# A two-layer recurrent block on eight cores: the FFN output block ahead of the layer-1 block in TensorE's loop

### What does this kernel compute?

```python
# layer 0, per batch element: x is [2048, 1024]
xn = layernorm(x)
s  = recurrence0(xn) @ output_w.T                 # 64 states, the scan is over tokens
h  = gelu(xn @ ternary(W1).T + b1)                # 4096 hidden
g  = silu(h @ ternary(W2).T + b2)
x  = x + s * g
# layer 1
xn = layernorm(x)
dt = clip(softplus(bitlinear(xn, W_dt)), 0.001, 1)   # bitlinear: int8-like xn, ternary W
b  = clip(bitlinear(xn, W_x[:D]), -5, 5); c = clip(bitlinear(xn, W_x[D:]), -5, 5)
alpha  = exp(dt * A)                              # A = -softplus(A_log)
prefix = cumprod(alpha); h = prefix * cumsum(dt * b / shift(prefix))   # over tokens
y  = h * tanh(c)
x  = x + y * silu(xn @ (ternary(weight) * scale).T)
```

### What does the change do?

In each piece c of the three loops, the call of `ffn2(g, c)` is moved ahead of `l1(g - 1, c)` in TensorE's program. The waits in front of each, the PSUM banks, and the programs of the other engines stay as they are.

```diff
                 for c in range(DC):
                     if c >= 2:
                         omm(g, c - 2, 6 + c % 2)
+                    ffn2(g, c)
                     l1(g - 1, c)
-                    ffn2(g, c)
                 omm(g, 6, 6)
                 omm(g, 7, 7)
```

### What does the profiler show before the change?

How to read it: one execution, slowest core, us unless ns; L and a number is a source line. 1 busy time by engine, 2 the same in 40 slices (tenths; PEclk the granted TensorE clock), 3 DMA queues, 4 the chain that set the end, 5 groups by cost and what they waited for, 6 DMA issues and landing times.

```text
span 1174.3 us, 11940 instructions; the slowest of 8 cores (1166.0 to 1174.3 us)
## 1 busy us (share of the span) xinstructions
PE 853.3 (73%) x3978; PEld 389.7 (33%) x3978; DVE 708.2 (60%) x1200; ACT 645.6 (55%) x823; POOL 64.9 (6%) x102
## 2 busy tenths in 40 slices
PE   3215666888557767778688799998879999637860
PEld 3212222333224333333234344443434444333320
DVE  2647866833327425767763128887312888846995
ACT  1338986855436645564646554555654455374552
POOL 0000000000020000000120000111000011100000
PEclk9999888999968888989889899998989999758795
DMA  4896047877647544564540001223000122300121
GB/s 124 281 334 191 0 140 194 252 248 231 189 140 227 162 159 127 123 146 135 116 109 18 0 1 27 45 51 74 19 1 1 28 41 50 71 1 8 20 25 20
DMA packets 32907, 121.32 MB, mean 103 GB/s; under 512 B 4496, under 2 KB 4752, under 8 KB 31568
## 3 DMA queue, kind: packets, MB, share of 16 engines
q1 hardware_dynamic: 21680, 76.52, 20.9%
q0 software_dynamic: 10016, 27.27, 12.2%
q10 hardware_dynamic: 1152, 16.78, 4.4%
HBM read 102.73 MB, written 17.83 MB: 103 GB/s over the span
## 4 chain that ended last, share of the span: by engine, by line
PE 33%; issue 22%; DVE 16%; DMA 16%; ACT 11%; POOL 1%; SPq 0%; DVEq 0%; ACTq 0%; POOLq 0%
PE ps L306 14%; PE ps L342 12%; DMA stage<-w2p 8%; DMA xtile<-x 4%; PE ps L316 2%; ACT stage L814 2%; DMA stage<-l1p 2%; DMA outT<-xring 1%; DVE l1q L570 1%; DVE l_c L606 1%; ACT L839 1%; DVE l_c L641 1%; PE ps L375 1%; DVE absc L574 1%; DVE l_ha L632 1%
## 5 line engine op out<-in xcount | busy, mean ns | idle before, releaser
L342 PE MATMUL ps<-xslot,l1q 128*128 128x512 bf16 x1024 | 249.4, 406 | 38.0 <-ACT l_gt L940 19.2
L306 PE MATMUL ps<-xslot,w1q 128*128 128x512 bf16 x1024 | 260.3, 412 | 23.0 <-DVE w1q L564 19.3
L316 PE MATMUL ps<-hq,w2q 128*128 128x512 bf16 x768 | 169.7, 379 | 0.0
L342 PEld LDWEIGHTS ps<-xslot,l1q 128*128 128x128 fp8e4 x1024 | 103.5, 103 | 178.5 <-issue 77.9
L306 PEld LDWEIGHTS ps<-xslot,w1q 128*128 128x128 fp8e4 x1024 | 103.7, 105 | 157.9 <-issue 70.7
L820 ACT ACTIVATE hq<-ps,vp 128x512 bf16<-128x512 f32 x128 | 87.4, 689 | 120.8 <-PE ps L306 120.2
L316 PEld LDWEIGHTS ps<-hq,w2q 128*128 128x128 fp8e4 x768 | 75.1, 98 | 90.6
L814 ACT ACTIVATE stage<-stage,scl 128x1024 int32<-128x1024 f32 x64 | 72.0, 1143 | 45.8 <-DMA stage<-w2p 32.9
L574 DVE TENSOR_REDUCE absc<-stage 128x1 f32<-128x1024 f32 x56 | 67.6, 1212 | 45.9 <-DMA stage<-l1p 32.3
L931 ACT ACTIVATE l_al<-l_al 128x512 f32<-128x512 f32 x32 | 20.2, 631 | 122.7 <-DVE l_al L613 122.7
L601 DVE SCALAR_TENSOR_TENSOR l_z<-ps,scl,rhorow 128x512 f32<-128x512 f32 x32 | 23.8, 745 | 88.2 <-PE ps L342 87.0
(11 more groups left out here) (137 smaller groups left out, 1275.5 us busy)
## 6 DMA issues: line engine op xcount, KB each, us to landing
stage<-w2p SPq DMA_DIRECT2D x64, 512.0 KB, 4.8
stage<-l1p SPq DMA_DIRECT2D x64, 512.0 KB, 4.7
w1f<-w1p ACTq DMA_DIRECT2D x8, 2048.0 KB, 12.7
xtile<-x SPq DMA_DIRECT2D x16, 512.0 KB, 14.6
xring<-xT POOLq DMA_DIRECT2D x32, 256.0 KB, 3.8
outT<-xring POOLq DMA_DIRECT2D x32, 256.0 KB, 3.7
outT<-l_c POOLq DMA_DIRECT2D x32, 256.0 KB, 4.9
xnspill<-xslot POOLq DMA_DIRECT2D x1, 1024.0 KB, 4.3
```

The costliest lines, as they stand in the source:

```text
L306: m = e.matmul(bank(b), w1q[p][:, c * 128:(c + 1) * 128], X[g][:, c, :], start=(c == 0), stop=(c == DC - 1))
L316: m = e.matmul(bank(b), w2q[j][:, c * 128:(c + 1) * 128], hq[j][:], start=(j == 0), stop=(j == J - 1))
L342: m = e.matmul(bank(w), l1q[4 * c + w][:, d * 128:(d + 1) * 128], src[:, d, :], start=(d == 0), stop=(d == DC - 1))
```

### How fast was the old version?

| | us |
|---|---|
| median of the runs | 1182.42 |
| the profiled execution's own time | 1176.11 |
| its span on the slowest core | 1174.3 |
| TensorE matmul busy | 853.3 (73%) |
| VectorE busy | 708.2 (60%) |
| ScalarE busy | 645.6 (55%) |
| TensorE's matmuls at `ffn2` (L316), 768 | 169.7 |
| TensorE's matmuls at `l1` (L342), 1024 | 249.4 |
| TensorE idle ahead of `omm` (L324), 32 | 59.1 |

### Faster or slower?

Change in run time: +13.3%.

The kernel takes 1339.51 us after the change (median of three runs, 1336.87 to 1340.11) against 1182.42 before: 13.3% slower, ratio 1.1331 with a 95% interval of 1.1302 to 1.136. In some executions the cores of one die run at a lower granted clock and the kernel takes 1 to 7% longer; such executions are left out of what follows (three of the kernel with the silu moved, 1203.72 to 1261.24 us, and one of each kernel with half the FFN block, 1286.31 and 1243.63 us).

A forecast was written before the change was run, and what follows sets the result against it. The prediction took a cycle between TensorE, VectorE and ScalarE to bound the loops; 97 us (loops 2 and 3) + 36 (loop 1) + 10 (slower restart) = 143 us more than before gave 1325 us, range 1296 to 1350.

The forecast's parts named there:

- a cycle of waits: Loops, between TensorE, VectorE and ScalarE: the FFN block joins the cycle, making it 21.6 us or more instead of 14.80.
- The FFN block is exposed in full: Loops 2 and 3: the FFN block is exposed about 7 times per loop, 48 us each loop, 97 us for both.
- six pieces of 6 us each: Loop 1: the first two pieces hide the FFN block in idle time, six others lose 6 us each, 36 us.
- the slow restart: Loops 2 and 3: TensorE runs slower after longer idle, about half of 1.7 us in 12 pieces, 10 us more.
- The 1.7 us: Slowdown behind idle, from 24 matmuls taking 7.00 us in loop 1 against 5.30 in loop 2.
- The rival of the prediction: Loops: the silu does not hang on its own piece's layer-1 block; old cycle stays, about 1182 us; same time, chance 0.02.

### Why was the prediction right, and which term was too small?

The forecast was 1325 us with a range of 1296 to 1350; the kernel took 1339.51, against 1182.42 before.

**The main cause is a cycle of waits, and it is shown.** A piece is one of the eight rounds of a loop. ScalarE does the silu of FFN block c-1 behind the exponentials of layer-1 block c, TensorE's one-matmul product waits for that silu, and in the changed order the next FFN block and then the next layer-1 block stand behind the product. So from the third on every piece is the sum of four things that used to overlap in part: 9.0 us from the first 24 layer-1 matmuls to the silu's end, 0.7 to the end of the product, 9.5 for the FFN block and 5.2 for the next 24 matmuls, 24.4 us in the second loop where it was 14.80. Before, the FFN block ran within those 9 us. The loss is 157.1 us, and TensorE's idle time ahead of the product went from 59.1 to 206.2 us. With TensorE's order left as changed and only the silu moved ahead of the exponentials, the kernel took 1183.9 us, ratio 1.0043 to the kernel before on the same chip, and TensorE's idle time for the silu fell from 206.2 to 49.3 us. So the new order does the harm only together with the silu's place behind the layer-1 chain: with both the kernel loses 157.1 us, with the new order and an early silu 0.4%. The FFN block also waits for that silu itself, because its PSUM bank (the buffer that its matmuls write) is the one the silu reads; which of the two waits holds it was not separated, and both end with the same instruction.

The Trainium skill, "TensorE: Matmul & The Clock Gate", section "Step-by-step: what each phase is for", says that TensorE's matmuls stay in program order and only weight loads may be pulled ahead. The trace agrees: during the 7.42 us of idle ahead of the product no matmul of the next layer-1 block starts, though the PSUM bank of its first 8 had been read out by VectorE at 751.3 us, some 4 us before that idle began.

**The FFN block is exposed in full: right.** The prediction took 48 us for each of loops 2 and 3, seven times the 6.9 us of a block. In the chain of waits of the second loop the block stood once before and stands eight times after. Leaving out half of each block in the changed order shortened a piece by 3.39 us, the time of the 16 matmuls (3.45); leaving it out in the order of before did not make the kernel faster (ratio 1.0216), and lengthened TensorE's idle time from 0.50 to 3.96 us in a piece.

**Loop 1 was 36 us by forecast and 36.0 by measurement; the mechanism is right, the match to a tenth is luck.** The forecast was six pieces of 6 us each. Pieces there went from 20.80 to 27.21 us; the six rounds from the loop's first one-matmul product to its seventh grew by 38.7 us (from 121.4 to 160.2), and the stretch ahead of them became 2.8 us shorter, mostly because the loop's first layer-1 block no longer starts behind an idle of 10.5 us (24 matmuls in 5.19 us instead of 7.63). The prediction's reason, that the first two blocks hide in idle time that was there before and the others lose about a microsecond less than a block because the weight tiles came a little later than the silu, is in keeping with the trace (before, TensorE still waited 4.3 us in five pieces for the tiles, behind the product). The slower clock cancels out in good part: before, the layer-1 block behind the idle paid for it (7.00 us for 24 matmuls), now the FFN block does (9.03 us for 32 against 6.91 at full clock), and the layer-1 block is back at 5.19.

**The term that was too small is the slow restart: 10 us by forecast, about 26 measured.** The prediction took half of 1.7 us in 12 pieces of loops 2 and 3. In loop 2 the six FFN blocks behind an idle took 9.50, 9.25, 9.07, 8.97, 8.93 and 8.90 us, together 13.2 us more than six times 6.91; loop 3 has 12.8. With TensorE kept busy through the gap by matmuls of no use, the blocks took 7.01 us, a piece 21.71 us instead of 24.41, and the kernel 1309.11 us, 131.9 more than the kernel before. The 1.7 us, read from one row of loop 1, was halved without a measurement behind it: behind 7.4 to 7.9 us of idle a block lost 1.8 to 2.6 us. With the measured term the sum is 97 + 36 + 26 = 159 us, and the loops grew by 160.1 us in the trace.

**The rival of the prediction, that the silu does not hang on the layer-1 block of its own piece, is out:** TensorE waited for it in every piece from the third of a loop on, and moving the silu removed the wait.

### What carries over to other kernels?

Before two blocks on one engine change places, follow the wait ahead of them round through the other engines' programs: if what it waits for stands there behind work that the second block releases, everything between the wait and that block is added to each round. The block that fills the gap belongs behind the one that starts the chain; or the waited-for instruction is moved ahead of the chain, which here gave back all but 0.4%. In the sum, charge the slower clock behind a new idle with the whole of what a row shows, not with half of it: here, in the loops, idle of some 4 us and more cost the block behind it 1.4 to 2.9 us.

### What did the runs show of the hardware that was not expected?

Less work made the kernel slower. With half of each FFN block left out in the order of before, TensorE's idle of 0.50 us became 3.96 us, the layer-1 block behind it took 9.89 us instead of 7.08, and the kernel took 1205.1 us instead of 1177.19. In these traces the restart cost did not grow with the idle: FFN blocks took 8.9 to 9.4 us (6.91 at full clock) behind 4.2 to 4.6 us of idle, in the first loop of the kernel with matmuls of no use in the gap, and 8.8 to 9.1 us behind 10.6 to 11.1 us, in the first loop of the changed kernel. Behind 0.94 us they took 7.01.

The granted clock of the 5.3 us behind a 7.42 us idle was 0.53, and 1.00 right after. "TensorE: Matmul & The Clock Gate" of the Trainium skill, section "What's actually happening", gives two levels for idle and busy, 1.2 and 2.4 GHz; this trace agrees, the 0.53 of full speed being close to the lower one and the 1.00 being the upper.
